# A subtract on GpSimd and the gate's last steps on VectorE, moved in the order of a mixture-of-experts and low-rank kernel

## The edit

GpSimd's subtract for x_lo's second half is issued ahead of all eight pieces of W2 and no longer between the fourth and the fifth. On VectorE `accumulate(0)` moves from behind chunk 6's h_lo to behind chunk 7's, behind three steps of the gate. `gate_inverse` moves from chunk 8 to chunk 7, `gate_parts` from chunk 9 to chunk 8, and `widen` from chunk 10 to chunk 9. No operation is added or removed.

```diff
@@ gpsimd
+            pool.wait_ge(x_in[1], 16)
+            pool.wait_ge(x1_hi_in, 16)
+            pool.tensor_tensor(x_lo[:, half(1), :], xT[:, half(1), :], x_hi[:, half(1), :].bitcast(F32),
+                               ALU.subtract).then_inc(x1_lo, 1)
             for r in range(R):
-                if r == R // 2:
-                    pool.wait_ge(x_in[1], 16)
-                    pool.wait_ge(x1_hi_in, 16)
-                    pool.tensor_tensor(x_lo[:, half(1), :], xT[:, half(1), :], x_hi[:, half(1), :].bitcast(F32),
-                                       ALU.subtract).then_inc(x1_lo, 1)
                 pool.wait_ge(W2_hi_in[r // (R // 2)], 16)
                 pool.wait_ge(W2_in[r // (R // 2)], 16)
                 pool.tensor_tensor(W2_lo[:, r, :], W2[:, r, :], W2_hi[:, r, :].bitcast(F32),
@@ vector
-                    5: [gate_exp_sum, gate_softmax], 6: [gate_compare, gate_order, gate_rank, lambda: accumulate(0)],
-                    7: [gate_largest, gate_norm], 8: [gate_inverse, gate_weights, gate_blocks],
-                    9: [gate_parts], 10: [widen], 11: [copy_weights],
+                    5: [gate_exp_sum, gate_softmax], 6: [gate_compare, gate_order, gate_rank],
+                    7: [gate_largest, gate_norm, gate_inverse, lambda: accumulate(0)],
+                    8: [gate_weights, gate_blocks, gate_parts], 9: [widen], 11: [copy_weights],
```

## What the kernel has to compute

```python
# gate: token means, scaled and shifted by the condition, softmax, the best two of four, normed
gate_logits = concat(full_agg, hp_agg, wp_agg) @ gate_w + gate_b
gate_scores = softmax(gate_logits * (1 + scale) + shift)
topk_w, topk_i = top_k(gate_scores, 2)
topk_w = topk_w / (topk_w.sum(-1, keepdims=True) + 1e-8)      # w_be: the weights by expert
for e in range(4):
    y = gelu(x @ ew1[e] + eb1[e]) @ ew2[e] + eb2[e]
    out = out + w_be[:, e] * mask[e] * y
x1 = x + out + gelu(x @ sw1 + sb1) @ sw2 + sb2
# low-rank block: c is the layer-normed condition
w = gelu(c @ W1 + bias1) @ W2 + bias2                         # split into a1, b1, a2, b2
mid = gelu(x1 @ base_down + (x1 @ a2) @ b2)
x2 = x1 + x1 + mid @ base_up + (mid @ b1) @ a1
```

## Baseline

| what | before |
|---|---|
| time, median of 3 runs | 70.65 us (70.37 to 70.71) |
| time of the profiled execution, and its span | 70.72 us, 68.9 us |
| TensorE busy | 64.5 us (94%) |
| VectorE busy | 52.9 us (77%) |
| ScalarE busy | 51.3 us (74%) |
| GpSimd busy | 38.3 us (56%) |
| granted TensorE clock | 0.999 |
| TensorE's share of the chain that ended last | 87% |
| h_lo of a chunk on VectorE (L833) | mean 615 ns |
| copy of x's second half to x_hi: its issue on GpSimd | 16.83 to 17.43 us |
| the same, from issue to landing | 6.1 us |

### One profiled run, no edit

The page is one execution under the profiler, slowest core; times in us unless marked ns, Lnnn a source line. Parts: engine busy times, 40 slices in busy tenths (PEclk is TensorE's granted clock), DMA queues, the critical chain, the costliest instruction groups (busy, mean ns, idle before and its releaser), DMA issues.

```text
span 68.9 us, 1132 instructions
## 1 busy us (share of the span) xinstructions
PE 64.5 (94%) x318; PEld 53.3 (77%) x318; DVE 52.9 (77%) x144; ACT 51.3 (74%) x91; POOL 38.3 (56%) x48
## 2 busy tenths in 40 slices
PE   3987999999999999999999999999999999999940
PEld 3745757588877889997888878888788899999830
DVE  0359988977999998837399966597999969878740
ACT  0837699999999888965777777899998669685400
POOL 6591679998799908999999900000599500000000
PEclk9999999999999999999999999999999999999999
DMA  0989999999999993000000000330030000000053
GB/s 2 228 229 340 328 407 432 420 409 433 378 391 339 418 371 114 10 10 0 0 0 0 0 0 0 86 76 0 0 76 0 0 0 0 0 5 0 0 190 114
DMA packets 4070, 10.00 MB, mean 145 GB/s; under 512 B 536, under 2 KB 1312, under 8 KB 3552
## 3 DMA queue, kind: packets, MB, share of 16 engines
q1 hardware_dynamic: 3040, 6.36, 27.0%
q0 software_dynamic: 720, 3.41, 14.1%
q10 hardware_dynamic: 304, 0.16, 0.8%
HBM read 9.02 MB, written 0.52 MB: 138 GB/s over the span
## 4 chain that ended last, share of the span: by engine, by line
PE 87%; DMA 5%; DVE 2%; ACT 1%; SPq 1%; issue 1%; DVEq 0%
PE Y L530 12%; PE Y L525 12%; PE Z L501 12%; PE Z L498 12%; PE Z L508 12%; PE Y L528 12%; DMA xT<-in_xT 5%; PE S L557 3%; PE S L556 3%; PE Z L599 1%; PE S L577 1%; PE S L576 1%; PE S L599 1%; PE S L590 1%; DVE x_lo L646 1%; PE Z L590 1%
## 5 line engine op out<-in xcount | busy, mean ns | idle before, releaser
L435 ACT ACTIVATE Z<-Z,cols 128x512 f32<-128x512 f32 (+1 forms) x40 | 24.2, 604 | 7.7 <-PE Z L508 7.1
L833 DVE TENSOR_TENSOR h_lo<-Z,h_hi 128x512 fp32r<-128x512 f32 (+1 forms) x40 | 24.4, 615 | 5.9 <-ACT h_hi L445 5.8
L445 ACT ACTIVATE h_hi<-Z 128x512 fp32r<-128x512 f32 (+1 forms) x39 | 21.2, 545 | 1.2
L498 PE MATMUL Z<-x_hi,w_hi 128*128 128x512 f32 (+1 forms) x40 | 14.6, 366 | 0.5 <-DVE w_hi L636 0.5
L525 PE MATMUL Y<-h_hi,w_hi 128*128 128x512 f32 (+1 forms) x40 | 14.9, 373 | 0.0
L530 PE MATMUL Y<-h_lo,w_hi 128*128 128x512 f32 (+1 forms) x40 | 14.8, 371 | 0.0
L501 PE MATMUL Z<-x_lo,w_hi 128*128 128x512 f32 (+1 forms) x40 | 14.7, 368 | 0.0
L528 PE MATMUL Y<-h_hi,w_lo 128*128 128x512 f32 (+1 forms) x40 | 14.6, 364 | 0.0
L508 PE MATMUL Z<-x_hi,w_lo 128*128 128x512 f32 (+1 forms) x40 | 14.5, 366 | 0.0
L353 POOL TENSOR_TENSOR w_lo<-w,w_hi 128x512 fp32r<-128x512 f32 x9 | 11.4, 1296 | 3.0 <-DVE w_hi L636 2.4
L389 POOL TENSOR_TENSOR W_lo<-W,W_hi 128x512 fp32r<-128x512 f32 x8 | 10.1, 1304 | 2.0 <-DMA W_hi<-in_W 2.0
(11 more groups left out here) (121 smaller groups left out, 71.3 us busy)
## 6 DMA issues: line engine op xcount, KB each, us to landing
w<-in_w SPq DMA_DIRECT2D x10, 256.0 KB, 5.7
W<-in_W SPq DMA_DIRECT2D x2, 1024.0 KB, 9.9
W_hi<-in_W POOLq DMA_DIRECT2D x2, 1024.0 KB, 9.6
w_hi<-in_w POOLq DMA_DIRECT2D x2, 512.0 KB, 9.3
xT<-in_xT SPq DMA_DIRECT2D x2, 256.0 KB, 3.9
x_hi<-in_xT POOLq DMA_DIRECT2D x1, 256.0 KB, 6.1
other<-summand SPq DMA_DIRECT2D x4, 64.0 KB, 2.3
out<-oT SPq DMA_DIRECT2D x1, 256.0 KB, 2.1
```

Of the source, the lines that this page charges most:

```text
L435: nc.scalar.activation(Z[i % NZ][:, 0:n], Z[i % NZ][:, 0:n], ACT.Gelu_apprx_tanh, bias=cols[:, b:b + 1]).then_inc(h_ok, 1)
L445: nc.scalar.activation(h_hi[:, i % NH, 0:n], Z[i % NZ][:, 0:n], ACT.Copy).then_inc(hi_ok, 1)
L498: pe.matmul(o, w_hi[:, e, f, ws], x_hi[:, xs, ts], start=True, stop=False)
L833: nc.vector.tensor_tensor(h_lo[:, s, 0:n], Z[i % NZ][:, 0:n], h_hi[:, s, 0:n].bitcast(F32), ALU.subtract).then_inc(lo_ok, 1)
```

## A guess before measuring

TensorE was taken to bound the stretch from 20 to 33 us. The terms, 0.26 + 0.24 = 0.50 us off 70.65 us, gave a forecast of 70.15 us, range 69.85 to 70.45.

## On the chip

New time over old: 0.9952, so close to no change.

| what | before | after |
|---|---|---|
| time, median of 20 runs | 70.62 us (70.34 to 70.97) | 70.22 us (70.05 to 71.78) |
| ratio to before | | 0.9952, 95% interval 0.9932 to 0.9973 |
| profiled execution: time, span | 70.72 us, 68.9 us | 70.06 us, 68.3 us |
| VectorE busy | 52.9 us | 52.6 us |
| GpSimd busy | 38.3 us | 38.3 us |

The kernel is 0.34 us faster (0.0048 of 70.62), between 0.19 and 0.48 us by the interval. Ratios leave out runs more than 1.5% above a kernel's fastest run, the medians do not. The shortest of the 20 runs are 70.34 us before and 70.05 us after, 0.29 us apart. The two profiled executions are 0.66 us apart, nearly twice that, so part of their difference cannot belong to the change.

What follows compares the result with a forecast made beforehand.

Steps and rivals of the forecast that it cites:

- The gate's term: TensorE's waits for h_lo (20.14 us) and wspread (22.48 us) go; of 0.38 us only about 0.26 passes unit 3's bank wait.
- the two waits: TensorE's waits for h_lo at 20.14 us, about 0.09 us lost, and for wspread at 22.48 us, about 0.29 us.
- The subtract's term: TensorE's wait at 32.41 us for x_lo's second half, about 0.24 us, goes wholly; GpSimd's subtract fits before W2's first piece.
- The strongest way to slower: x's copy lands at 26.06 us, delaying W2's first piece: 0.7 lost against 0.50 won, 70.85 us; over 0.5% slower: 0.06.

## Review

### Why the prediction held in its time and not in one of its terms

**What made the kernel faster.** The new order on VectorE takes 0.28 us off TensorE's path to the second half: the h_lo of chunk 7 no longer stands behind an accumulate of 0.6 us, and the gate's last steps end ahead of the product that needs them. In two executions with the same start and no wait for x_lo, one before and one after the change, that is the difference of the products, from the first output product of unit 3 to the end. The shortest of 20 runs say the same, 70.05 us against 70.34. The earlier subtract on GpSimd makes sure that this is not waited away at the next join, where x_lo's second half is needed. Both parts are wanted where x_lo would be late: with the subtract moved alone the kernel took 0.9997 of before (0.9968 to 1.0026), with the gate's order alone 0.9994 (0.9962 to 1.0027), with both 0.9952 (0.9932 to 0.9973), and with the gate's order and the subtract put only one piece earlier, behind three of W2's pieces instead of four, 0.9948 (0.9920 to 0.9977). These intervals touch or overlap a little; that a late x_lo takes the gate's gain away is shown by the pair of kernels with the subtract one piece later, below.

**The time.** 70.15 us was forecast with 69.85 to 70.45, and 70.22 measured; a gain of 0.50 us was forecast, and 0.34 measured. The range reaches 0.30 us to either side, further than the 0.24 us of the term that did not hold, so a time within it does not confirm that term.

**The gate's term, 0.26 us, held.** The prediction took 0.38 us for the two waits and let only 0.26 through, since VectorE would come 0.1 us later to the accumulate that frees the bank for the first output product of unit 3. The first two profiles, before and after, have 0.11 and 0.24 us for the two waits, and 0.06 us given back where it said: 0.29 us passed. The second profile of the kernel before, which started as the one after did, has 0.10 + 0.24 - 0.06 = 0.28. Against it the accumulate came 0.09 us later (25.17 against 25.08), and its end at 25.77 is the 25.9 forecast once the 0.12 us of the earlier start is added.

**The subtract's term, 0.24 us, was mis-sized as a gain over before.** The prediction said that it goes wholly. The wait did go, but in the kernel before it is not in every execution. x_lo stood behind four pieces of W2, which start when W2's rounded copy lands, and that start was 26.06 us in the profile before and 24.83 us when the same kernel was profiled again; there TensorE did not wait for x_lo at all, and the run took 70.38 us instead of 70.72: 0.24 us for the wait and 0.12 for the load of TensorE's first product (6.19 and 6.07 us) make up the difference within 0.02. Moved alone, the subtract showed nothing that can be measured. The measured gain leaves about 0.34 - 0.28 = 0.06 us for it over the average of runs, which is a difference and was not measured by itself: with the interval of the gain it is anything from nothing to about 0.20 us.

**That the terms are two savings to be added was the wrong picture.** They shorten two paths that meet at one product, and the later one counts. With the gate's order alone and x_lo at its old place, W2's first piece started at 26.07 in the profiled run, and TensorE's x_lo product loaded at 32.40 against 32.41 before. With the subtract put one piece later, so that x_lo was always late, the kernel took 71.59 us with the new order of the gate and 71.57 with the old, and x_lo's load followed W2's first piece by 7.58 and 7.56 us. So the part that brings little of its own is needed for the other part's gain.

**The strongest way to slower did not come.** It asked for the copy of x to land only with W2's, at 26.06; the subtract began at 23.88 and W2's pieces were not delayed.

Not settled is how often W2's copy is late, and why. Eight executions of seven kernels were profiled; in the six that had a wait for it the first piece started at 24.83 us once and between 25.80 and 26.27 us five times, so the late landing is no rare accident, and in the other two the copy had landed by 25.21 and 25.54 us. These two are the ones with the subtract ahead of W2's pieces, so it is not excluded that the subtract's place helps the landing. Against that stand the 24.83 us with the subtract in its old place, and x's copy: it lands before the subtract starts and still was quickest in the same two (5.3 and 5.6 us from issue, 5.7 to 6.2 in the others).

### What to carry to other kernels

Before two small waits on one engine are added up, look whether the second hangs on the first engine's arrival or on another path with a time of its own; if it does, the saving is that of the later path, and parts that show no gain alone can gain together. A wait that ends with a transfer's landing is a sample of one: a second profile of the unchanged kernel shows whether it belongs to the kernel or to that execution. Work that needs only early data belongs ahead of work that waits for a late transfer in the same in-order queue.

### What the runs showed that was not expected

The landing of the same transfers moved by more than the whole effect. W2's first piece on GpSimd started at 24.83 us in one profile of the kernel before and at 26.06 in the other.

The start of TensorE moved too, and with it the span. Its first product began at 6.10 us after the change and at 6.74 with the subtract alone, where ScalarE's rounding of x had waited for the transfer until 4.90 us instead of 3.69. With the gate's order alone, and with the old order and the subtract behind five pieces, the first product took 0.71 us where it took 0.47 in the other six profiles. Of the gate's order alone:

```profile
6.16 0.71 PE L498 MATMUL Z<-x_hi,w_hi 128*128 128x512 f32 x1
6.66 0.58 PE L501 MATMUL Z<-x_lo,w_hi 128*128 128x512 f32 x1
7.08 0.40 PE L498 MATMUL Z<-x_hi,w_hi 128*128 128x512 f32 x1
```

By the third product the duration is the ordinary one, and TensorE's loads are then 0.3 us later than in the profile before. The granted clock reads 1.00 from 6 to 7 us in this run as in the others, so the profile does not show why these products took longer. Such starts are as large as the gain measured here, so single profiled spans cannot be compared without taking the start off first.
